# New engine orders, graph biases beside the adjacency matrix, and the gate bias on GpSimd in a graph, LSTM and attention block

**Trace summary.** How to read it: one execution, slowest core, us unless ns; L and a number is a source line. 1 busy time by engine, 2 the same in 40 slices (tenths; PEclk the granted TensorE clock), 3 DMA queues, 4 the chain that set the end, 5 groups by cost and what they waited for, 6 DMA issues and landing times.

```text
span 93.2 us, 1882 instructions; the slowest of 8 cores (90.0 to 93.2 us)
## 1 busy us (share of the span) xinstructions
PE 81.9 (88%) x611; PEld 67.3 (72%) x611; DVE 70.7 (76%) x260; ACT 63.1 (68%) x203; POOL 11.7 (13%) x21
## 2 busy tenths in 40 slices
PE   4958796979999999999999999999588995999950
PEld 1314594869999899999999999777256874766620
DVE  1029999229699994856989797784999999999980
ACT  0502450248698959977867788372999999999910
POOL 3005499500000000000020000220002000000000
PEclk9999999999999999999999999999999999999999
DMA  1998998000000000000000000000000000001031
GB/s 19 224 201 159 276 418 330 11 0 0 11 0 4 0 0 0 0 7 0 0 0 0 0 0 7 0 0 4 0 0 0 7 4 0 0 0 56 7 106 62
DMA packets 2601, 4.46 MB, mean 48 GB/s; under 512 B 416, under 2 KB 1696, under 8 KB 2592
## 3 DMA queue, kind: packets, MB, share of 16 engines
q1 hardware_dynamic: 2160, 3.82, 14.5%
q10 hardware_dynamic: 432, 0.52, 1.7%
HBM read 3.82 MB, written 0.52 MB: 47 GB/s over the span
## 4 chain that ended last, share of the span: by engine, by line
PE 50%; ACT 23%; DVE 16%; DMA 6%; issue 2%; POOL 1%
ACT probs L695 14%; PE gate_ps L508 11%; PE gate_ps L549 10%; PE gate_ps L505 8%; DMA xn<-x_nat 6%; ACT gate L666 4%; PE work_ps L471 4%; DVE stats L715 2%; PE work_ps L625 2%; PE gate_ps L605 2%; PE gate_ps L523 2%; DVE h_nat L748 2%; PE work_ps L605 2%; ACT probs_t L706 2%; DVE mv L719 1%
## 5 line engine op out<-in xcount | busy, mean ns | idle before, releaser
L666 ACT ACTIVATE gate<-gate_ps,gate_bias 128x128 f32<-128x128 f32 (+2 forms) x78 | 26.4, 412 | 7.4 <-PE gate_ps L549 4.6
L508 PE MATMUL gate_ps<-h_t,wih 128*128 128x128 f32 (+1 forms) x104 | 16.8, 295 | 0.0
L695 ACT ACTIVATE probs<-probs,neg_max 128x256 f32<-128x256 f32 x32 | 15.9, 512 | 0.0
L508 PEld LDWEIGHTS gate_ps<-h_t,wih 128*128 128x128 f32 x104 | 14.7, 189 | 0.4 <-issue 0.2
L549 PE MATMUL gate_ps<-h_step,whh 128*128 128x128 f32 (+1 forms) x80 | 12.7, 294 | 0.0
L549 PEld LDWEIGHTS gate_ps<-h_step,whh 128*128 128x128 f32 x80 | 10.8, 190 | 0.7 <-issue 0.3
L673 ACT ACTIVATE tanh_c<-cell 128x256 f32<-128x256 f32 (+2 forms) x22 | 7.8, 360 | 2.7 <-DVE cell L807 2.0
L408 POOL TENSOR_TENSOR rstd<-veps,minus_half 128x2 f32<-128x2 f32 x4 | 2.8, 690 | 50.1 <-DVE veps L722 50.1
L874 DVE CUSTOM_DVE_ANT_0 probs<-work_ps,mask 128x256 f32<-128x256 f32 x16 | 6.0, 420 | 1.3 <-PE work_ps L593 1.2
L645 ACT ACTIVATE h_nat<-h_nat,rstd 128x128 f32<-128x128 f32 x8 | 2.7, 392 | 6.3 <-POOL rstd L402 5.1
L695 ACT ACTIVATION_READ_ACCUMULATOR probs<-probs,neg_max 128x1 f32 x32 | 6.6, 205 | 0.0
(11 more groups left out here) (143 smaller groups left out, 187.5 us busy)
## 6 DMA issues: line engine op xcount, KB each, us to landing
wih<-wih_t SPq DMA_DIRECT2D x2, 512.0 KB, 9.5
whh<-whh_t SPq DMA_DIRECT2D x1, 512.0 KB, 10.4
xt<-x_t SPq DMA_DIRECT2D x1, 512.0 KB, 10.0
out<-y_t SPq DMA_DIRECT2D x4, 128.0 KB, 1.8
adjt<-adj_t ACTq DMA_DIRECT2D x1, 256.0 KB, 6.0
xn<-x_nat SPq DMA_DIRECT2D x2, 128.0 KB, 5.8
xn<-x_nat ACTq DMA_DIRECT2D x2, 128.0 KB, 6.5
whh<-whh_t SPq DMA_DIRECT2D x1, 256.0 KB, 9.2
```

The lines of the kernel that those rows point to most:

```text
L508: last = mm(gate_ps[s][:, part, at:at + n], wih[:, p - 1, g, :], window(s, i), start=first, stop=FIRST[i], skip_group_check=True)
L666: nc.scalar.activation(gate[:, s, i % 2, g, 0:n], gate_ps[s][:, part, at:at + n], ACT.Tanh, bias=gate_bias[:, p - 1, g:g + 1], scale=(1.0 ...
L695: last = nc.scalar.activation(probs[:, s, stage[2], qt, :], probs[:, s, stage[2], qt, :], ACT.Exp, scale=-1.0, bias=neg_max[:, s, b, qt, h ...
```

**Old kernel.**

| what | value |
| --- | --- |
| time, median of 3 (range) | 94.95 us (94.83 to 95.41) |
| the profiled execution | 95.0 us; span of its slowest core 93.2 us |
| granted TensorE clock, dies | 0.998 and 1.000 |
| PE busy | 81.9 us, 88% |
| DVE busy | 70.7 us, 76% |
| ACT busy | 63.1 us, 68% |
| POOL busy | 11.7 us, 13% |

**Task.**

```python
h = relu(layernorm(x))
h = relu(einsum('ts,bsh->bth', adj, h @ Wg0 + bg0))
h = relu(einsum('ts,bsh->bth', adj, h @ Wg1 + bg1))
for p in 1, 2, 3, 4:                      # LSTM over windows of p rows
    wins = h[:, :T // p * p].reshape(-1, p, H)
    h[:, p - 1 : T // p * p : p] = lstm_last(Wih[p-1], Whh[p-1], bih[p-1], bhh[p-1], wins)
x = x + h
q, k, v = split(relu(layernorm(x)) @ W)   # 4 heads of 32
mask = where(adj == 0, -inf, 0)
x = x + softmax(q @ k.T / sqrt(32) + mask) @ v
```

**Change tried.** All five lists are new. In the head B0c and C1c go from VectorE to ScalarE, the gate bias ("bias") from VectorE to GpSimd, the mask moves from the head to the LSTM's fifth step, and the three filler matmuls ("zr") move from the head to the attention part. B0 gives its sum with the minus sign in it, bg0 and bg1 come as two columns behind adj, and bg1 is added inside C1 by a matmul with a diagonal that GpSimd forms. The LSTM biases come in the transfer of the graph weights, and the first two LSTM weights come in two transfers. `ZEROS` is empty, so `zeros` emits nothing; it only moves the claim of a bank ahead of other waits.

```diff
@@ ORDER, the first lines of each list, and the last of scalar and vector @@
     "tensor": [
-        ("B0", 0), ("zr", 0, 3), ("G1", 0, 0), ("G2", 0, 0), ("G1", 0, 1), ("C1", 0), ("G3", 0, 0), ("G2", 0, 1), ("G1", 1, 0),
-        ("G3", 0, 1), ("G4", 0), ("G2", 1, 0), ("G1", 1, 1), ("x", 0, 0, 0), ("xl", 0, 0, 0), ("G3", 1, 0),
+        ("B0", 0), ("G1", 0, 0), ("C1", 0), ("G2", 0, 0), ("G1", 0, 1), ("G3", 0, 0), ("G2", 0, 1), ("G1", 1, 0),
+        ("G3", 0, 1), ("G4", 0), ("G1", 1, 1), ("G2", 1, 0), ("x", 0, 0, 0), ("xl", 0, 0, 0), ("G2", 1, 1),
...
+        ("T2", 1, 0), ("h", 1, 10, 1), ("V", 1, 0), ("zr", 0, 3), ("V", 0, 1), ("T1", 1, 1), ("S", 0, 0), ("K", 1, 0),
...
     "scalar": [
-        ("LC", 0, 0), ("LC", 0, 1), ("Z", 0, 0), ("LC", 1, 1), ("LC", 1, 0), ("H2", 0, 1), ("H2", 0, 0),
-        ("Z", 1, 1), ("ga", 0, 0, 0), ("ga", 0, 0, 1), ("th", 0, 0), ("ga", 0, 1, 0), ("ga", 0, 1, 1), ("th", 0, 1),
+        ("LC", 0, 0), ("B0c", 0), ("LC", 0, 1), ("C1c", 0), ("LC", 1, 0), ("Z", 0, 1), ("LC", 1, 1), ("Z", 1, 0),
+        ("H2", 0, 0), ("H2", 0, 1), ("ga", 0, 0, 0), ("ga", 0, 0, 1), ("th", 0, 0), ("ga", 0, 1, 0), ("ga", 0, 1, 1),
...
-        ("ga", 1, 10, 0), ("ga", 1, 10, 1), ("EX", 0, 6), ("th", 1, 10), ("QC", 1, 0), ("EX", 0, 5), ("PC", 0, 6),
-        ("EX", 0, 7), ("EX", 0, 4), ("EX", 0, 1), ("HN", 1, 1), ("VC", 1, 0), ("PC", 0, 7), ("KC", 1, 0),
-        ("EX", 0, 0), ("EX", 0, 3), ("PC", 0, 5), ("EX", 0, 2), ("VC", 0, 0), ("RD", 0, 1), ("EX", 1, 1),
+        ("QC", 0, 0), ("QC", 0, 1), ("th", 1, 9), ("KC", 0, 1), ("ga", 1, 10, 0), ("ga", 1, 10, 1), ("EX", 0, 6),
+        ("th", 1, 10), ("EX", 0, 4), ("VC", 1, 0), ("EX", 0, 7), ("VC", 0, 1), ("EX", 0, 5), ("PC", 0, 4), ("EX", 0, 0),
+        ("EX", 0, 1), ("PC", 0, 5), ("KC", 1, 1), ("EX", 0, 2), ("EX", 0, 3), ("VC", 0, 0), ("EX", 1, 0), ("PC", 0, 7),
...
     "vector": [
-        ("LA", 0, 0), ("LB", 0, 0), ("LA", 0, 1), ("LB", 0, 1), ("LA", 1, 1), ("B0c", 0), ("LA", 1, 0), ("LB", 1, 1),
-        ("LB", 1, 0), ("H1", 0, 0), ("Z", 0, 1), ("bias", 0), ("C1c", 0), ("H1", 0, 1), ("Y1", 0, 0), ("Z", 1, 0),
-        ("Y1", 0, 1), ("H1", 1, 0), ("H2L", 0, 0), ("H2L", 0, 1), ("Y1", 1, 0), ("H1", 1, 1), ("c", 0, 0),
-        ("mask", 0), ("hh", 0, 0), ("Y1", 1, 1), ("c", 0, 1), ("hl", 0, 0), ("hh", 0, 1), ("H2L", 1, 0), ("hl", 0, 1),
+        ("LA", 0, 0), ("LB", 0, 0), ("LA", 0, 1), ("LB", 0, 1), ("LA", 1, 0), ("Z", 0, 0), ("LB", 1, 0), ("H1", 0, 0),
+        ("LA", 1, 1), ("H1", 0, 1), ("Y1", 0, 0), ("LB", 1, 1), ("Y1", 0, 1), ("H2L", 0, 0), ("Z", 1, 1), ("H1", 1, 0),
+        ("H1", 1, 1), ("H2L", 0, 1), ("c", 0, 0), ("Y1", 1, 0), ("hh", 0, 0), ("Y1", 1, 1), ("hl", 0, 0), ("c", 0, 1),
...
-        ("MX", 0, 0), ("MX", 0, 2), ("MX", 0, 3), ("KC", 1, 1), ("PC", 0, 4), ("QC", 1, 1), ("VC", 0, 1),
-        ("PC", 0, 1), ("RC", 0, 1), ("MX", 1, 1), ("MX", 1, 0), ("MX", 1, 2), ("MX", 1, 3), ("PC", 0, 3),
+        ("BN", 1, 1), ("MX", 0, 0), ("MX", 0, 2), ("NM", 1, 1), ("MX", 0, 1), ("HN", 1, 1), ("MX", 0, 3), ("KC", 1, 0),
+        ("QC", 1, 0), ("QC", 1, 1), ("RC", 0, 1), ("PC", 0, 6), ("MX", 1, 0), ("MX", 1, 1), ("MX", 1, 3), ("MX", 1, 2),
...
     "gpsimd": [
-        ("PW1", 0, 0), ("PW1", 0, 1), ("PW1", 1, 1), ("PW1", 1, 0), ("W", 1), ("W", 0), ("W", 2), ("PW2", 0, 0),
+        ("PW1", 0, 0), ("diag", 0), ("bias", 0), ("PW1", 0, 1), ("PW1", 1, 0), ("PW1", 1, 1), ("W", 0), ("W", 1),
...
@@ sync @@
-            sp.dma_start(lstm_bias[:], lstm_b).then_inc(lstm_b_in, 16)
-            sp.dma_start(wih[:, 0:SPLIT_P], wih_t[:, 0:SPLIT_P]).then_inc(wih_in, 16)
+            for p in range(SPLIT_P):
+                sp.dma_start(wih[:, p], wih_t[:, p]).then_inc(wih_in[p], 16)
@@ gpsimd @@
+                if name == "diag":
+                    pool.wait_ge(adj_t_in, 16)
+                    pool.wait_ge(ident_ready, 1)
+                    nc.gpsimd.tensor_tensor(bg1_diag[:], ident[:], bg1_col.to_broadcast([P, P]), ALU.mult).then_inc(diag_ready, 1)
+                elif name == "bias":
+                    pool.wait_ge(gcn_w_in, 16)
+                    nc.gpsimd.tensor_tensor(bias_sum[:], lstm_bias[:, 0], lstm_bias[:, 1], ALU.add).then_inc(bias_step, 1)
+                    pool.wait_ge(zeroed, 4)
+                    pool.wait_ge(bias_step, 1)
+                    nc.gpsimd.tensor_tensor(gate_bias[:], bias_sum[:], bias_scale[:], ALU.mult).then_inc(gate_bias_ready, 1)
@@ tensor @@
                 elif name == "C1":
                     pe.wait_ge(*was_read(("B0", 0)))
                     dst = claim(stage)
+                    pe.wait_ge(gcn_w_in, 16)
+                    pe.wait_ge(diag_ready, 1)
                     for t in range(HALF_T):
-                        last = mm(dst[:, t * D:(t + 1) * D], minus_bias0[:, t * P:(t + 1) * P], wg1, start=True, stop=True)
+                        mm(dst[:, t * D:(t + 1) * D], minus_ones[:], bg1_diag[:], start=True, stop=False)
+                        last = mm(dst[:, t * D:(t + 1) * D], minus_bias0[:, t * P:(t + 1) * P], wg1, start=False, stop=True)
@@ scalar @@
+                elif name == "B0c":
+                    use = ("B0", 0)
+                    act.wait_ge(*was_filled(use))
+                    act.wait_ge(adj_t_in, 16)
+                    nc.scalar.activation(minus_bias0[:], bank_of(use)[:, 0:T], ACT.Copy, scale=bg0_col).then_inc(*release(use))
+                elif name == "C1c":
+                    use = ("C1", 0)
+                    act.wait_ge(*was_filled(use))
+                    nc.scalar.activation(bias1[:].rearrange("p t d -> p (t d)"), bank_of(use)[:, 0:HALF_T * D], ACT.Copy,
+                                         scale=-1.0).then_inc(*release(use))
```

More of the change, by code:

```diff
@@ L70 @@
     "tensor": [
[22 rows of a table removed]
[21 rows of a table added]
     ],
     "scalar": [
[18 rows of a table removed]
[16 rows of a table added]
     ],
     "vector": [
[18 rows of a table removed]
-        ("OUT", 0, 0), ("OUT", 1, 1), ("OUT", 1, 0),
[17 rows of a table added]
+        ("RC", 1, 0), ("OUT", 0, 0), ("OUT", 1, 1), ("OUT", 1, 0),
     ],
     "gpsimd": [
-        ("PW1", 0, 0), ("PW1", 0, 1), ("PW1", 1, 1), ("PW1", 1, 0), ("W", 1), ("W", 0), ("W", 2), ("PW2", 0, 0),
-        ("PW2", 0, 1), ("PW2", 1, 0), ("PW2", 1, 1),
+        ("PW1", 0, 0), ("diag", 0), ("bias", 0), ("PW1", 0, 1), ("PW1", 1, 0), ("PW1", 1, 1), ("W", 0), ("W", 1),
+        ("W", 2), ("PW2", 0, 0), ("PW2", 0, 1), ("PW2", 1, 0), ("PW2", 1, 1),
     ],
@@ L141 @@
     ],
+}
+ZEROS = {
 }
@@ L214, with graph_block @@
 USES, BEFORE_GATES = bank_uses()
-def graph_block(nc, x_nat, x_t, adj_t, gcn_w, adj_q, wih_t, whh_t, lstm_b, qkv_w, out):
+def graph_block(nc, x_nat, x_t, adj_t, gcn_w, adj_q, wih_t, whh_t, qkv_w, out):
     with ExitStack() as ctx:
@@ L229, in graph_block @@
         warm, table_warm = sb("warm", [P, BANK], BF16), sb("table_warm", [P, 1])
-        minus_half, ones = sb("minus_half", [P, TILES]), sb("ones", [P, P])
+        minus_half, minus_ones = sb("minus_half", [P, TILES]), sb("minus_ones", [P, P])
+        bias_scale, bg1_diag = sb("bias_scale", [P, MAX_SKIP, 4]), sb("bg1_diag", [P, P])
         xn = sb("xn", [P, STREAMS, TILES, D])
         xt = sb("xt", [P, STREAMS, PARTS, SB, 2, QW])
-        adjt = sb("adjt", [P, HALF_T, T])
-        gcn = sb("gcn", [P, 3 * D + 1])
-        wg0, wg1, bg1_rep, bg0_col = gcn[:, 0:D], gcn[:, D:2 * D], gcn[:, 2 * D:3 * D], gcn[:, 3 * D:3 * D + 1]
+        adj_in = sb("adj_in", [P, HALF_T * T + 2])
+        adjt = adj_in[:, 0:HALF_T * T].rearrange("p (t q) -> p t q", t=HALF_T)
+        bg0_col, bg1_col = adj_in[:, HALF_T * T:HALF_T * T + 1], adj_in[:, HALF_T * T + 1:HALF_T * T + 2]
+        gcn = sb("gcn", [P, 2 * D + 8 * MAX_SKIP])
+        wg0, wg1 = gcn[:, 0:D], gcn[:, D:2 * D]
+        lstm_bias = gcn[:, 2 * D:].rearrange("p (a k g) -> p a k g", a=2, k=MAX_SKIP)
         wih, whh = sb("wih", [P, MAX_SKIP, 4, P]), sb("whh", [P, MAX_SKIP - 1, 4, P])
-        lstm_bias = sb("lstm_bias", [P, 2, MAX_SKIP, 4])
         wqkv = sb("wqkv", [P, 3, D])
@@ L281, in graph_block @@
         x_nat_in, x_t_in, adj_t_in, gcn_w_in = [sems(f"x_nat_in{s}_") for s in range(STREAMS)], sem("x_t_in"), sem("adj_t_in"), sem("gcn_w_in")
-        adj_q_in, wih_in, wih_rest_in, whh_in, whh_rest_in, lstm_b_in, qkv_w_in = (
-            sem(n) for n in ("adj_q_in", "wih_in", "wih_rest_in", "whh_in", "whh_rest_in", "lstm_b_in", "qkv_w_in"))
-        warm_ready, ones_ready, zeroed, ident_ready = (sem(n) for n in ("warm_ready", "ones_ready", "zeroed", "ident_ready"))
+        adj_q_in, wih_in, wih_rest_in, whh_in, whh_rest_in, qkv_w_in = (
+            sem(n) if n != "wih_in" else [sem(f"wih_in{p}_") for p in range(SPLIT_P)]
+            for n in ("adj_q_in", "wih_in", "wih_rest_in", "whh_in", "whh_rest_in", "qkv_w_in"))
+        warm_ready, ones_ready, zeroed, ident_ready, diag_ready = (
+            sem(n) for n in ("warm_ready", "ones_ready", "zeroed", "ident_ready", "diag_ready"))
```

(54 more changed lines are left out.)

**Forecast.** Bounds: shared engines' order, mostly VectorE, in the first 18 us; TensorE from 31 to 52 us; ScalarE and VectorE from 72 to 82 us. Sum: 94.95 - 1.1 - 0.2 = 93.65 us; predicted 93.6 us, range 92.6 to 95.0 us.

**Effect.** New time over old: 1.019, so slower.

| | before | after |
| --- | --- | --- |
| time, median of 4 (range) | 95.18 us (94.83 to 95.48) | 97.13 us (97.01 to 97.93) |
| ratio | | 1.019, 95% interval 1.0135 to 1.0244 |
| profiled execution; span of its slowest core | 95.0 us; 93.2 us | 97.93 us; 96.1 us |
| PE, DVE, ACT busy on that core | 81.9, 70.7, 63.1 us | 83.5, 70.0, 63.8 us |

The kernel became slower by 1.9%. The first thing to read is the list of cores of the changed kernel: span and mean granted clock.

A forecast was written before the change was run, and what follows sets the result against it.

The forecast's parts named there:

- The three filler matmuls leave a wait there and win nothing of their own: Head, TensorE: moving the three fillers out was claimed to leave only a wait, with no gain of its own.
- First h_hi 1.1 us earlier, of which TensorE keeps all: Head: 2.72 us off VectorE, only partly returned, brings first h_hi 1.1 us sooner; a full TensorE hands all on.
- C1's place in the queue: Head, TensorE: C1, now ahead of G2 and the second G1, costs 0.6 us for matmuls and as much for queueing.
- The gate bias: Head, VectorE: it holds the engine from 12.54 to 14.37 us, so taking it off frees 1.83 us.
- A few PSUM copies move from ScalarE to VectorE: 0.2 us sooner: Tail: ScalarE's last exponentials come perhaps 0.3 us sooner, VectorE takes some back; 0.2 us gain.
- The named way to the other side: Tail: copies on full VectorE, with three fillers, delay row maxima over 2 us; 96.0 us; slower by over 1% 0.14.
- The split of the first weights is off the path: First LSTM weights in two transfers: no gain claimed, since the wait for them is over before h_hi.

**Why the prediction was wrong.**

The forecast was 93.6 us, faster by 1.4%; measured were 97.13 us, slower by 1.9%. Two things made the difference. The new LSTM and attention orders give back what the new head wins, so that the median span of the eight cores stood still (92.95 us before, 93.05 us after). And TensorE's granted clock fell to half on one late core, whose stretch up to the first h_hi took 1.64 us longer; that core set the time. In the profiled execution the slowest span grew by 2.9 us: 0.26 from a later input, 1.64 from the stretch with the fall, minus 0.88 because the x matmul follows the first h_hi sooner, plus 0.94 in the LSTM stretch and 0.95 between the first and last exponential.

- **"The three filler matmuls leave a wait there and win nothing of their own": this step failed.** They had been read as removable work, because the clock stood at 1.00 in every stretch of the profile before; it stood there with the fillers in place. Without them the late core did 1.13 us of matmuls between 5.64 and 9.21 us and then ran at 1.2 GHz until about 13 us; first h_hi came 12.87 us after its input, against 11.20 us on a core that kept its clock. Taking them out of the kernel before, and nothing else, gave 97.24 us against 95.70 (ratio 1.018, 1.0071 to 1.0296), with a core at 0.958 to 0.964 setting the time in every execution. In the traces no core fell in the head with fillers there (0 of 40 cores, one with inputs almost as late among them), and 2 of 24 fell without. The Trainium skill, in "TensorE: Matmul & The Clock Gate", under "What's actually happening", puts it as "the default state is throttled, and activity releases the throttle". By that rule fillers in a wait are work with a purpose, and the two falls in these traces agree.
- **The fall isn't certain in every execution, nor on every late core.** The changed kernel repeated on another chip took 95.91 us beside 95.76 us for the one before; inputs landed by 5.34 us in its profile, and no core was under 0.985 in any of four executions. In the first profile a core without fillers, with waits of 1.10 and 0.93 us, kept its clock, while in the old kernel without fillers one with 0.79 and 1.06 us lost it. The metric is the maximum over eight cores, so it takes only one; the profile of one good execution doesn't show the risk.
- **"First h_hi 1.1 us earlier, of which TensorE keeps all": the first half came out on the middle cores and missed on the late ones; the second half was wrong.** The median over eight cores went from 17.49 to 16.31 us, 1.2 us earlier; that the size matches is in part luck, since a second trace with the old head (its fillers left out) had its median at 16.82 us. On a late core that kept its clock, first h_hi stayed where it was, measured from its first statistics: 11.23 us before, 11.20 us after. One of the costs set against the gain was too large: C1's place in the queue was put at 0.6 us, but on that core G2's input z_t was ready at 9.94 us and G2 followed behind C1 at 10.21 us, 0.3 us. The gate bias had been counted at 1.83 us of VectorE. On core 7 of the kernel before the same instructions took 0.42 us (10.41 to 10.83 us), because GpSimd's subtraction and cast for the LSTM weights weren't running beside them; some 1.4 us of the term was waiting for GpSimd. The change took the bias off VectorE, and the next instruction there, a subtraction over two tiles, met the same neighbour: 1.91 us instead of 0.47. With that subtraction moved behind the y_nat addition in the changed kernel (fillers in the head), it no longer held that up, and h_hi came 0.59 us earlier. The Trainium skill's "GPSIMD Engine Reference" says under "1. Specifications" that GpSimd's SBUF interfaces are shared with VectorE and contend with instructions in a 2-port mode or with two SBUF inputs; the trace agrees, since the y_nat addition, which has one PSUM input, took 0.41 us beside the same GpSimd subtraction. A further gain, 0.88 us between h_hi and the x matmul, was not a term of the forecast.
- **What the later orders do was not costed.** "TensorE keeps all" took for granted that a full TensorE stays full. The new orders idle it 2.27 us instead of 1.14 us from the first x matmul to the first exponential, at equal work. With the old later orders behind the new head and its fillers, the kernel took 94.75 us (ratio 0.991, 0.9837 to 0.9987), against 96.57 us with the new ones.
- **"A few PSUM copies move from ScalarE to VectorE: 0.2 us sooner": the sign was wrong.** The last exponential came 0.95 us later after the first. ScalarE's work was the same (20.05 and 19.95 us), but it now idles 0.85 us, 0.6 us of it for VectorE's row maxima. The named way to the other side had this mechanism, but with over 2 us, and with the moved fillers as a cost. They are the opposite: with fillers in the head only, two cores fell to 0.50 in the attention part, and on one of them the exponentials took 21.66 instead of 20.30 us.
- **"The split of the first weights is off the path"** agrees with the trace, as the first x matmul waits for h_hi and not for the weights. It wasn't tested alone.

Open: which single exchanges in the LSTM and attention orders cost the 0.94 and 0.95 us; what decides which late core falls; and how much of the 97.13 us the clock explains in the three executions without a trace, whose longest cores had a mean clock of 0.975 or 0.976 in two and 0.982 in one. The clock isn't the only thing that makes a core long. With the fillers put back in the changed kernel no core was under 0.985, and yet two of four executions took 97.17 and 97.72 us with the slowest core at 1.000. That kernel was 1.1% above the one before with an interval from -0.3% to +2.5%, so its time doesn't measure the fall.

**What to carry to other kernels.**

Fillers in a wait for inputs can be what holds the clock on a late core; before they are removed or moved, look at the mean clock of the slowest core in several executions, and not at one profile with the fillers in place. After a new order, compare the time between fixed marks (first x matmul, first and last exponential) rather than the span: on cores that kept their clock the marks agree within 0.2 us and show a loss of 0.9 us that eight differing arrivals hide. When an instruction is far longer than its twin on another core, find its neighbour on the other engine first; moving it away only hands the wait to the next one.

**What the hardware showed that was not expected.**

- The clock fell with no idle time longer than 1.61 us in one trace (1.13 us of matmuls between two waits of 1.61 and 0.84 us) and 1.06 us in another (the same matmuls between 0.79 and 1.06 us). A third core, with 1.10 and 0.93 us, kept it. With three more fillers (0.81 us) in that place no traced core fell there, not even one with a first wait of 1.42 us.
- The same fall came in the attention part, where TensorE was busy 1.19 and 1.03 us in two stretches of 2 us, on two cores of eight, while a third with the same load (1.19 and 1.02 us) kept 1.00.
- One VectorE instruction pair took 0.47 or 1.91 us, and a bias instruction of 8 columns 0.17 or 1.15 us; the long ones had GpSimd's two-input subtraction beside them.
